# Moving the running sum of y from VectorE to TensorE and ScalarE in a selective scan

### Which function is being tuned?

```python
def step(h, inp):
    d, ut, bt, ct = inp
    h = jnp.exp(d[..., None] * A) * h + (d * ut)[..., None] * bt[:, :, None, :]
    y = jnp.einsum('bkdn,bkn->bkd', h, ct)
    return (h, y)
...
y = out_y[:, 0] + inv_y[:, 0] + wh_y + invwh_y
```

### Which lines change?

TensorE puts the running y into the banks with an identity matmul that starts the sum, and all eight products are added on top of it. ScalarE then copies the banks to `yt`; it does so at n = 2 of the next step, ahead of the decays. VectorE's additions are gone. In the first direction ScalarE's three fills of a chunk's `yt` stand together at n = 0, where before there was one each at n = 2, 3 and 4.

```diff
+                def put_y(it, q):
+
+                    i = q // SUBS % 2
+                    if q % SUBS == 0:
+                        pe.wait_ge(y_in[i], tiles(it + 1))
+                    for j in range(NJ):
+                        pe.wait_ge(y_done, at(it, q) * NJ + j + 1)
+                        pe.matmul(ybank[:, j, 0:LINE], ident[:, :], lines(yt[i], j, col, first_line(q)),
+                                  start=True, stop=False)
+
                 def add_up(it, q, n):
 
                     pe.wait_ge(prod_done, at(it, q) * N + n + 5)
                     for j in range(NJ):
-                        if n == 0:
-                            pe.wait_ge(y_done, at(it, q) * NJ + j + 1)
                         mm = pe.matmul(ybank[:, j, 0:LINE], ident[:, :], prod[n % 4][:, j, :],
-                                       start=n == 0, stop=n == N - 1)
+                                       start=False, stop=n == N - 1)
                     mm.then_inc(acc_done, 1)
...
+                        if n == 2:
+                            put_y(it, q)
                         if n >= 2:
                             add_up(it, q, n - 2)
...
+                def take_y(it, q, j):
+                    i = q // SUBS % 2
+                    if j == 0:
+                        act.wait_ge(acc_done, (at(it, q) + 1) * N + 4)
+                    act.activation(lines(yt[i], j, col, first_line(q)),
+                                   ybank[:, j, 0:LINE].rearrange("p (l a b) -> p l a b", l=2, b=WS),
+                                   ACT.Copy).then_inc(y_done, 1)
...
+                        if before and n == TAKE:
+                            for j in range(NJ):
+                                take_y(*before, j)
                         if n < N - 2:
                             decays(it, q, n + 2)
...
-                        if turn == 0 and q % SUBS == 0 and n >= 2 and n < 2 + NJ:
-                            start_sums(it, q, n - 2)
+                        if turn == 0 and q % SUBS == 0 and n == 0:
+                            for j in range(NJ):
+                                start_sums(it, q, j)
...
-                def take_y(it, q, j):
-                    i = q // SUBS % 2
-                    if j == 0:
-                        if q % SUBS == 0:
-                            dve.wait_ge(y_in[i], tiles(it + 1))
-                        dve.wait_ge(acc_done, (at(it, q) + 1) * N + 4)
-                    v = lines(yt[i], j, col, first_line(q))
-                    dve.tensor_tensor(v, ybank[:, j, 0:LINE].rearrange("p (l a b) -> p l a b", l=2, b=WS),
-                                      v, ALU.add).then_inc(y_done, 1)
-
                 def step(it, q, last, before):
                     two = ahead(it, q, 2, last)
                     for n in range(N):
                         drive_in(it, q, n)
-                        if before and n == TAKE:
-                            take_y(*before, 0)
-                        if before and n == TAKE + 1:
-                            take_y(*before, 2)
...
                         scan(it, q, n)
-                        if before and n == TAKE:
-                            take_y(*before, 1)
```

More of the change, by code:

```diff
@@ L1706, in _ @@
                 if turn == 0:
+                    act.sem_inc(y_done, NJ)
                     act.preload_act_table_set("natural_log_exp_and_others")
@@ L1762, in _ @@
                     carry_out(NPAIR - 1, QS - 1, n)
+                for j in range(NJ):
+                    take_y(NPAIR - 1, QS - 1, j)
             @block.gpsimd
@@ L1843, in _ @@
             def _(dve):
-                if turn == 0:
-                    dve.sem_inc(y_done, NJ)
                 def split(it, q):
@@ L1921, in _ @@
                 pairs(dve, step)
-                for j in range(NJ):
-                    take_y(NPAIR - 1, QS - 1, j)
         with nc.Block() as block:
```

### Where does the old version spend its time?

How to read it: one execution, slowest core, us unless ns; L and a number is a source line. 1 busy time by engine, 2 the same in 40 slices (tenths; PEclk the granted TensorE clock), 3 DMA queues, 4 the chain that set the end, 5 groups by cost and what they waited for, 6 DMA issues and landing times. The chain is left out here.

```text
span 22710.6 us, 270891 instructions
## 1 busy us (share of the span) xinstructions
PE 17960.7 (79%) x76616; PEld 9224.0 (41%) x76616; DVE 18963.9 (84%) x22819; ACT 12197.1 (54%) x25209; POOL 14509.1 (64%) x6461
## 2 busy tenths in 40 slices
PE   3999999989877777777777777777777777777777
PEld 2666666656433333332333332333333333333355
DVE  6777777764889999998998888999999888998966
ACT  1333333322137777666666665666666566666633
POOL 1222222212038888887888888888888888888832
PEclk9999999999988888888888888888888888888889
DMA  5000000025742222224444433233233343444367
GB/s 114 27 27 27 27 27 27 27 84 195 174 122 70 74 76 75 66 71 84 91 83 85 90 79 87 80 93 93 84 89 92 74 90 80 90 85 84 81 197 209
DMA packets 1862698, 1946.59 MB, mean 86 GB/s; under 512 B 1378877, under 2 KB 1700479, under 8 KB 1811073
## 3 DMA queue, kind: packets, MB, share of 16 engines
q1 hardware_dynamic: 1836800, 1819.19, 33.2%
q0 software_dynamic: 24576, 113.27, 1.3%
HBM read 1412.67 MB, written 519.64 MB: 85 GB/s over the span
## 5 line engine op out<-in xcount | busy, mean ns | idle before, releaser
L1586 PE MATMUL ybank<-prod,ident 128*128 128x384 f32 x18432 | 8379.2, 593 | 908.3 <-DVE yt L1897 898.5
L1828 POOL TENSOR_TENSOR prod<-state,cb 128x1152 f32<-128x1152 f32 x3072 | 7662.0, 2494 | 1723.0 <-DVE state L1886 1689.7
L1886 DVE TENSOR_TENSOR_SCAN state<-decay,carry,drive_b 128x1154 f32<-128x1154 f32 x3072 | 8036.8, 2616 | 422.2 <-DVE drive_b L1869 380.6
L1586 PEld LDWEIGHTS ybank<-prod,ident 128*128 128x128 f32 x18432 | 3990.0, 230 | 4730.3 <-issue 1711.6
L1676 ACT ACTIVATE decay<-delta,a_neg 128x384 f32<-128x384 f32 x9216 | 4959.4, 601 | 29.0 <-POOL delta L1798 23.1
L1869 DVE TENSOR_TENSOR drive_b<-du,bbank 128x1155 f32<-128x1155 f32 x3072 | 4195.5, 1366 | 417.7 <-issue 65.5
L1686 ACT ACTIVATE du<-carry 128x2 f32<-128x2 f32 x3072 | 631.1, 205 | 4050.6 <-DVE drive_b L1869 3884.1
L1577 PE MATMUL bbank<-bc,sel 96*128 96x384 bf16 x3072 | 1148.4, 374 | 1823.7 <-DVE drive_b L1869 1823.4
L343 POOL TENSOR_TENSOR a_centred<-a_xin,a_mean 96x3072 f32<-96x3072 f32 x48 | 323.9, 6749 | 3446.2 <-DMA a_xin<-x 3446.2
L1567 PE MATMUL pbank<-dts,dtw 25*128 25x384 f32 x2304 | 1177.9, 594 | 912.9 <-ACT relu L1641 879.9
L1577 PEld LDWEIGHTS bbank<-bc,sel 96*128 96x128 bf16 x3072 | 313.5, 102 | 3423.5 <-DVE drive_b L1869 2881.4
(11 more groups left out here) (163 smaller groups left out, 26383.4 us busy)
## 6 DMA issues: line engine op xcount, KB each, us to landing
cb<-c_rows SPq DMA_DIRECT2D x768, 768.0 KB, 8.0
u<-xc SPq DMA_DIRECT2D x96, 2304.0 KB, 18.9
ysum<-yt SPq DMA_DIRECT2D x96, 2304.0 KB, 10.8
yt<-ysum SPq DMA_DIRECT2D x72, 2304.0 KB, 21.6
c_rows<-xf SPq DMA_DIRECT2D x144, 480.0 KB, 12.8
s_xt<-x SPq DMA_DIRECT2D x12, 4608.0 KB, 29.1
a_xin<-x SPq DMA_DIRECT2D x48, 1152.0 KB, 6.9
x<-a_xin SPq DMA_DIRECT2D x48, 1152.0 KB, 5.6
```

The source lines that it names most:

```text
L1586: mm = pe.matmul(ybank[:, j, 0:LINE], ident[:, :], prod[n % 4][:, j, :], start=n == 0, stop=n == N - 1)
L1828: pool.tensor_tensor(prod[n % 4][:, :, :], state[n % 4][:, :, 0:LINE], cb[q % 2][:, n:n + 1, :].broadcast_to([128, NJ, LINE]), ALU.mult).t ...
L1886: sc = dve.tensor_tensor_scan(out=h, data0=a, data1=d, initial=carry[:, n, first:first + 1], op0=ALU.mult, op1=ALU.add)
```

### How long did it take before?

| | us |
|---|---|
| median of 3 runs | 22734.47 |
| the profiled execution, its span | 22712.34, 22710.6 |
| VectorE, TensorE (matmul), GpSimd, ScalarE busy | 18963.9 (84%), 17960.7 (79%), 14509.1 (64%), 12197.1 (54%) |
| scan phase, first to last matmul into `ybank` | 6612.2 to 21660.9 |
| 12016 to 12055, about one step: VectorE, GpSimd, TensorE, ScalarE busy of 39.00 | 35.80, 34.52, 29.43, 25.79 |
| one fill of a third of `yt` by ScalarE in the first direction (`start_sums`), 72 in all | 1.56 |

### Did it help?

Change in run time: -0.72%.

The changed kernel takes 22580.45 us (median of 4 runs, 22570.01 to 22590.77), beside 22739.43 us for the kernel before on the same chip: 159 us less, a ratio of 0.9928 with a 95% interval of 0.9914 to 0.9943. That is faster, but less than half of the 350 us that were forecast.

The account below looks back on a forecast made before the run. VectorE was taken to set the scan's pace. Removing its additions, 1.07 us a step on average, gives 410 us over 384 steps; less about 60 us for fills leaves 350 us: 22390 us, 22240 to 22640 in 8 of 10 cases.

Parts of the forecast that it names:

- VectorE sets the pace, and an addition costs less than its length: Scan: the other engines mostly wait for VectorE; in a column step its three additions of y cost 1.34 us.
- 0.8 us a step in the row directions: Row directions: cost of VectorE's three additions of y, put at 0.8 us by shorter additions in the same places.
- TensorE's load of 1.8 us a step finds room: Scan step: three added matmuls of 0.59 us, 1.8 us; TensorE loses waits for VectorE's additions and has idle time later.
- its way to end slower: Bank of B after y's load 1.9 us late: each step loses 0.6 us, 22960 us; slower by over 0.2%: chance 0.12.
- The fills in the first direction cost 60 us: First direction: three 1.56 us fills together where ScalarE has little room; 2.4 us for each of 24 chunks, about 60 us.
- ScalarE's copies just fit, GpSimd does not bind: Scan step: three copies of 0.48 us, 1.4 us, just fit a 2.34 us gap that shrinks; GpSimd busy 34.5 of 39 us.

### Why was the prediction right in sign and wrong in size: TensorE's load found no room in the columns, and the additions cost less in the rows?

**The main cause.** The change makes the kernel 159 us faster, and not 350, because VectorE no longer adds y in a place where it sets the pace, and because it gives back nearly half of what that frees. In the two column directions TensorE's new load of y reads `yt` with a stride of eight words; its six matmuls last 4.38 us in a step, not 2.20, and the bank of B, which stands behind them in TensorE's order, comes after VectorE is ready for it. With that one instruction moved ahead of the first product's sums, and the load as slow as it is, the kernel took 22406.45 us; with the load reading neighbouring words and the order kept, 22422.02 us. Either way VectorE's wait for the bank of B in a column direction fell from 107 and 111 us to 3 us or less, and each column direction lost 62 to 75 us. Making ScalarE's copies twice as fast there left each direction within 2.1 us.

**VectorE sets the pace, and an addition costs less than its length: right.** The forecast was 1.34 us a step in a column direction, from four drives of the trace. A column step took 38.88 us before the change and 37.55 with the load's harm taken away, 1.33 us less.

**0.8 us a step in the row directions: too high.** The forecast put the additions' cost there at 0.8 us from their shorter lengths (0.53 us the shortest, 0.68 the median), and no row step was read. The kernel before shows it in its first direction (VectorE's timeline: the drive of n = 7, those of n = 2, 3 and 4 of the next step, and its n = 7):

```profile
8042.70 1.37 DVE L1869 TENSOR_TENSOR drive_b<-du,bbank 128x1155 f32<-128x1155 f32 x1
...
8055.72 1.37 DVE L1869 TENSOR_TENSOR drive_b<-du,bbank 128x1155 f32<-128x1155 f32 x1
8060.44 1.35 DVE L1869 TENSOR_TENSOR drive_b<-du,bbank 128x1155 f32<-128x1155 f32 x1
8064.91 1.37 DVE L1869 TENSOR_TENSOR drive_b<-du,bbank 128x1155 f32<-128x1155 f32 x1
...
8080.67 1.37 DVE L1869 TENSOR_TENSOR drive_b<-du,bbank 128x1155 f32<-128x1155 f32 x1
```

From n = 2 to n = 4 it is 9.19 us, and two undisturbed places take 8.74, so the three additions cost 0.45 us there: of the 0.55 us of each that stands between a drive and its scan, about half falls into the 0.26 us for which VectorE stands still there anyhow. The step was 8080.67 - 8042.70 = 37.97 us long, and a row step is 37.55 after the change. Over 96 steps that is 40 us instead of 77, in each of two directions; the third direction got 37.0 us shorter.

**TensorE's load of 1.8 us a step finds room: wrong in the column directions.** This is the step that failed. The forecast gave TensorE's load of y 1.8 us and let it run into TensorE's idle time later in the step. It takes 2.20 us in a row step and 4.38 in a column step, and idle time behind it did not help, because the bank that VectorE waits for stands behind it too. The load was priced at 0.59 us a matmul, the mean of the sums of products, whose words lie next to each other, and only three matmuls were counted, where the trace has two for each call. The price of a strided read stood in the trace of before: the projection that reads `u` in columns, with the same 384 columns out of 128 partitions (second direction, ns: min/median/max).

```profile
L1553 PE MATMUL pbank<-u,xpw x556: 867/870/915, 10351.1 to 13999.8; 128*56 128x384 f32 x186
```

In a row direction its shortest is 486 ns, its median 530. The new load came out at 868 to 869 ns in columns and 486 in rows, the projection's price in columns and its shortest in rows. The Trainium skill, SBUF — State Buffer, section "Door 1: The DMA port swizzle", says that accesses that stay in one 16-byte line of SBUF run at full speed and that each crossing into a new line pays. By that, words eight apart (32 bytes, in float32) would each touch a new line; the trace agrees with the direction, 869 against 486 ns. No run here tries a smaller stride.

The forecast had named this mechanism as its way to end slower: TensorE late with the bank of B after the load of y. It was put at 1.9 us past the waiting drive in every step; in a column step of the changed kernel the drive waited 1.08 us, and from 14200 to 17700 us, in the third direction, a row direction, no drive waited for the bank. And a late drive does not cost all of its lateness. Later in the step VectorE waits for the softplus chain, and that wait fell from 1.21 to 0.82 us: of 0.96 us that the late bank added, 0.39 came back and 0.57 stayed (38.12 - 37.55). So the mechanism took part of the gain instead of turning it.

**The fills in the first direction cost 60 us: nearly right.** With ScalarE's three fills of a chunk's `yt` spread again, a step earlier, the first direction got 69.8 us shorter, 2.9 us for each of 24 chunks instead of the 2.4 taken off. Some of it is again the bank of B: with that moved alone, the first direction got 29.6 us shorter.

**ScalarE's copies just fit, GpSimd does not bind: right.** The copies take 0.92 us in columns, twice the 0.48 forecast, and making them 0.48 there did not move VectorE's waits; what VectorE waits for ScalarE's start values (37.1 us) lies at the chunk starts of the first direction. GpSimd's products still waited 1301 us for the scans (1690 before).

The sum, direction by direction: forecast -19, -129, -77 and -129, some 350 in all; measured +33.5, -77.4, -37.0 and -76.4. The columns lack 104 us. The late bank took 136 us there (61.6 and 74.8, by the kernel with the bank moved), so some 32 us came in that the forecast had not counted. These are not taken apart by a run: VectorE's additions had waited 24.9 and 26.6 us for TensorE's banks before the change, which ended with them, and against that ten waits of VectorE in each column direction, whose reason the profile does not name, grew by 24.0 and 22.3 us. The rows' additions lack 41 us in the first direction and 40 in the third; the fills cost some 12 more.

### What carries over to other kernels?

When work moves to another engine, price it by a row of that engine that reads memory in the same pattern, not by one that has the same shape, and in each mode of the kernel (here rows and columns). An engine with idle time in the step can still be late in one place: look at what stands behind the new work in that engine's order and who waits for it. Here the one matmul that makes the bank of B, moved ahead of the sums, was worth 167 us over the four directions, about as much as the change itself (157 us).

### What did the runs show of the hardware that had not been expected?

A float32 matmul of 384 columns that reads words eight apart takes 868 to 869 ns instead of 486; ScalarE's copy out of the banks takes a median of 912 to 921 ns instead of 482 when it writes words eight apart, and VectorE's addition took 852 against 551 (medians). All three engines that work on `yt` pay for the stride, by a factor of 1.5 to 1.9.

One thing stays open: in the second and fourth direction VectorE stands idle ten times for a reason that the profile does not name, some 311 us or eight steps apart in the changed kernel, at most 3.6 us before and 5.6 after the change (31.9 and 55.9 us in all in the second, 33.6 and 55.9 in the fourth). No run looks for the reason. At 24.0 and 22.3 us it takes a part of what the change frees in the columns, and with the bank of B moved ahead most of it was still there (53.3 and 44.5 us).
